# A convolution block and a chunked selective scan: softplus summed on TensorE, step sizes routed through memory, and a new order of the work

### Which function is being tuned?

```python
xc = jax.nn.silu(conv3x3(xc) + conv_b)                       # DN = 192 channels
xs = stack([x0, x1, x0[:, :, ::-1], x1[:, :, ::-1]])         # by rows, by columns, both reversed
x_dbl = einsum("bkdl,kcd->bkcl", xs, x_proj_w)               # gives dts (6), B (16), C (16)
delta = softplus(einsum("bkrl,kdr->bkdl", dts, dt_w) + dt_b)
def step(h, inp):                                            # 16 states a channel
    dA = exp(d_l[..., None] * A)
    h = h * dA + (d_l * u_l)[..., None] * B_l
    y = einsum('bkdn,bkn->bkd', h, C_l)
y = layernorm(y0 + y1 + y2 + y3) * silu(z) @ out_proj_w
```

### What was edited?

1. **Softplus.** Before, log(1 + y) for y = exp(-|x|) was the smaller of a shifted logarithm and the product y * (1 + 5y/6)^-0.6. Now it is exp(-(|x| + 0.265 log(1 + 0.288 y) + 0.455 log(1 + 0.931 y))). ScalarE takes the two logarithms, TensorE adds the three terms in `pp` with diagonal weights `minus` (three matmuls of 128x512, `exponent`, "m" in `PP`, lag 3), and ScalarE takes the exponential from there (`small_part`). GpSimd's `product` and VectorE's `lesser` are gone.
2. **Step sizes by way of memory.** `both_halves` writes the 128 rows to `dlx` in memory, waits for that, and reads them back once for each state group: 5 transfers in place of 16. `dl` has another layout.
3. **C in fewer transfers.** `c_out` writes in 4 in place of 16; `c_rows` reads 8 a phase in place of 16, each for both halves of a pair of steps, in pieces of 1 KB in place of 4 KB.
4. **Convolution results** go to `pre`, which shares the buffer of `ye1`, and only the silu after them writes `u` and waits for it.
5. **New tables.** Order and steps of the users of `pp`, the diagonals, the chains and the transfers move; `pp` has 33 users a tile in place of 27.

```diff
+CD = (2, 2, 2, WPS, NG, MG, WPX)
-PP = [("cen", 1), ("var", 1), ("s10", 0), ("yf1", -1), ("d02", 0), ("ymean", -1), ("s11", 0), ("d10", 0),
-      ("xin0", 1), ("xin1", 1), ("yvar", -1), ("s12", 0), ("d11", 0), ("cv0", 1), ("cv1", 1), ("d12", 0),
-      ("xd0", 1), ("s00", 1), ("yout", -1), ("s01", 1), ("d00", 1), ("xd1", 1), ("z0", 1), ("z1", 1), ("yf0", 0),
-      ("s02", 1), ("d01", 1)]
+PP = [("d01", 0), ("cen", 1), ("m02", 0), ("var", 1), ("s10", 0), ("yf1", -1), ("d02", 0), ("m10", 0),
+      ("ymean", -1), ("xin0", 1), ("s11", 0), ("d10", 0), ("m11", 0), ("xin1", 1), ("yvar", -1), ("s12", 0),
+      ("d11", 0), ("cv0", 1), ("m12", 0), ("cv1", 1), ("d12", 0), ("xd0", 1), ("s00", 1), ("yout", -1),
+      ("m00", 1), ("z0", 1), ("z1", 1), ("s01", 1), ("d00", 1), ("m01", 1), ("xd1", 1), ("yf0", 0), ("s02", 1)]
-CHAINS = [(4, 1, 0), (11, 1, 1), (18, 1, 2), (32, 0, 0), (39, 0, 1), (46, 0, 2)]
-DUT = {12: (0, 1, 0), 20: (0, 1, 1), 25: (0, 1, 2), 40: (1, 0, 0), 47: (1, 0, 1), 7: (0, 0, 2)}
-L_LOG, L_PROD, L_MIN, L_U = 1, 2, 5, 5
-BUILD = {18: (0, 0), 19: (0, 2), 20: (0, 1), 21: (0, 3), 22: (1, 0), 23: (1, 2), 24: (1, 1), 25: (1, 3)}
+CHAINS = [(5, 1, 0), (12, 1, 1), (19, 1, 2), (33, 0, 0), (40, 0, 1), (47, 0, 2)]
+DUT = {13: (0, 1, 0), 20: (0, 1, 1), 27: (0, 1, 2), 41: (1, 0, 0), 0: (0, 0, 1), 7: (0, 0, 2)}
+L_LOG, L_SUM, L_U = 1, 3, 5
+BUILD = {19: (0, 0), 20: (0, 2), 21: (0, 1), 22: (0, 3), 24: (1, 0), 25: (1, 2), 26: (1, 1), 27: (1, 3)}
...
                 def both_halves(T, f, j):
-                    sp.wait_ge(reset_done, chain(T, f, j) + 1)
-                    for h in range(2):
-                        for e in range(2):
-                            top = JB * h + JC * e
-                            for g in range(NG):
-                                sp.dma_start(dl[JC * g:JC * g + JC, 2 * j + e, h, :],
-                                             dd[top:top + JC, 0, :]).then_inc(dl_in[j], 16)
+                    c = chain(T, f, j)
+                    sp.wait_ge(reset_done, c + 1)
+                    sp.dma_start(dlx[f, j], dd[:, 0, :]).then_inc(dl_out, 16)
+                    sp.wait_ge(dl_out, c * 16 + 16)
+                    for g in range(NG):
+                        sp.dma_start(dl[JC * g:JC * g + JC, j, :, :],
+                                     dlx[f, j].rearrange("(x c) t -> c x t", c=JC)).then_inc(dl_in[j], 16)
...
+                def c_rows(T, f, h):
...
                     if later(phase):
-                        sp.wait_ge(hc_done, phase * SPP + (LAST_STEP[h] + s + 1 - SPP))
+                        sp.wait_ge(hc_done, phase * SPP + (LAST_STEP[h] + 2 - SPP))
                     for g in range(NG):
-                        sp.dma_start(cc[JC * g:JC * g + JC, h, s, :],
-                                     cd[f, h, g, s].rearrange("w m t -> (w m t)").partition_broadcast(JC)
-                                     ).then_inc(cc_in[h][s], 16)
+                        src = cd[f, h].rearrange("s w g m t -> g (s w) (m t)")[g]
+                        sp.dma_start(cc[JC * g:JC * g + JC, h, :, :].rearrange("p s (w x) -> p (s w) x", w=WPS),
+                                     src.unsqueeze(0).broadcast_to([JC, TW, MG * WPX])).then_inc(cc_in[h], 16)
...
                 def step_size(T, f, j):
-                    c = chain(T, f, j)
-                    pool.wait_ge(sp_min, c + 1)
-                    if j > 0:
-                        pool.wait_ge(dl_in[j - 1], (T * 2 + f + 1) * DUPS)
-                    elif later(T * 2 + f):
-                        pool.wait_ge(dl_in[NJ - 1], (T * 2 + f) * DUPS)
+                    pool.wait_ge(pp_read, summed_by(T, f, j) + 1)
+                    if later(chain(T, f, j)):
+                        pool.wait_ge(dl_out, chain(T, f, j) * 16)
                     nc.gpsimd.tensor_tensor(dd[:, 0, :], sp_r[:], sp_y[:], ALU.add).then_inc(dl_done, 1)
...
+                def exponent(b, T, f, j):
+                    free_bank(b, f"m{f}{j}")
+                    pe.wait_ge(sp_act, chain(T, f, j) + 1)
+                    for i, part in enumerate((sp_a, sp_w, sp_v)):
+                        last = nc.tensor.matmul(pp[:], minus[:, i, :], part[:], start=i == 0, stop=i == 2)
+                    last.then_inc(pp_ready, 1)
...
                 def logarithms(T, f, j):
-                    c = chain(T, f, j)
-                    act.wait_ge(sp_exp, c + 1)
-                    nc.scalar.activation(sp_w[:], sp_y[:], ACT.Ln, scale=SP_B, bias=ones[:, 0:1]).then_inc(sp_ln, 1)
-                    nc.scalar.activation(sp_a[:], sp_y[:], ACT.Ln, bias=ones_up[:, 0:1])
-                    act.wait_ge(sp_ln, c + 1)
-                    nc.scalar.activation(sp_w[:], sp_w[:], ACT.Exp, scale=-SP_P).then_inc(sp_act, 1)
+                    act.wait_ge(sp_exp, chain(T, f, j) + 1)
+                    nc.scalar.activation(sp_w[:], sp_y[:], ACT.Ln, scale=SP_B[0], bias=ones[:, 0:1])
+                    nc.scalar.activation(sp_v[:], sp_y[:], ACT.Ln, scale=SP_B[1], bias=ones[:, 0:1]).then_inc(sp_act, 1)
+                def small_part(b, T, f, j):
+                    act.wait_ge(pp_ready, uses_before(b, f"m{f}{j}") + 1)
+                    nc.scalar.activation(sp_y[:], pp[:], ACT.Exp).then_inc(pp_read, 1)
...
                 def conv_silu(b):
                     act.wait_ge(pp_read, uses_before(b, "cv1") + 1)
-                    nc.scalar.activation(u[:], u[:], ACT.Silu).then_inc(u_done, 1)
+                    if has(b) and later(b + 1):
+                        act.wait_ge(hd_done, chain(b, 1, NJ - 1) + 1)
+                        act.wait_ge(ysum_done, (b * UNITS + PHASE_J.index(NJC - 1)) * 2 + 2)
+                    nc.scalar.activation(u[:], pre, ACT.Silu).then_inc(u_done, 1)
```

More of the change, by code:

```diff
@@ L1191, in front @@
                         steps_of(b, f, j)
+                    for T, f, j in chains_at(b, p, L_SUM):
+                        exponent(b, T, f, j)
                     if p in DUT:
@@ L1268, in conv_out @@
                     js = (0, 1) if part == 0 else (2,)
-                    if has(b) and later(b + 1):
-                        act.wait_ge(hd_done, chain(b, 1, js[-1]) + 1)
-                        act.wait_ge(ysum_done, (b * UNITS + PHASE_J.index(2 * js[-1] + 1)) * 2 + 2)
                     for i, j in enumerate(js):
                         rows = slice(JB * i, JB * i + JB)
-                        nc.scalar.activation(u[0:JB, j, :], pp[rows, :], ACT.Identity, bias=cbias[rows, part:part + 1])
-                        last = nc.scalar.activation(u[JB:128, j, :], rev(pp[rows, :], TOK), ACT.Identity,
+                        nc.scalar.activation(pre[0:JB, j, :], pp[rows, :], ACT.Identity, bias=cbias[rows, part:part + 1])
+                        last = nc.scalar.activation(pre[JB:128, j, :], rev(pp[rows, :], TOK), ACT.Identity,
                                                     bias=cbias[rows, part:part + 1])
@@ L1506, in body @@
                                 output(b)
-                        for T, f, j in chains_at(b, p, L_MIN):
-                            lesser(T, f, j)
                         if has(b):
```

90 lines of the change are left out of this document (43 added, 47 removed).

### Where does the old version spend its time?

How to read it: one execution, slowest core, us unless ns; L and a number is a source line. 1 busy time by engine, 2 the same in 40 slices (tenths; PEclk the granted TensorE clock), 3 DMA queues, 4 the chain that set the end, 5 groups by cost and what they waited for, 6 DMA issues and landing times.

```text
span 33556.8 us, 1070858 instructions
## 1 busy us (share of the span) xinstructions
PE 27452.2 (82%) x430430; PEld 10649.3 (32%) x430430; DVE 29993.4 (89%) x19623; ACT 23359.4 (70%) x37239; POOL 27851.2 (83%) x14461
## 2 busy tenths in 40 slices
PE   8998788888888888888888888888888888888887
PEld 2332333333333333333333333333333333333333
DVE  7887899999999999999999999999999999999998
ACT  4555677777777777777777777777777777777776
POOL 0000899999999999999999999999999999999998
PEclk9999999999999999999999999999999999999999
DMA  3333333333333333333333333333333333333333
GB/s 86 81 84 75 77 83 81 83 82 82 83 81 84 80 84 80 83 80 83 82 83 82 82 83 82 83 80 84 81 84 81 83 81 83 80 83 82 82 83 74
DMA packets 3326943, 2745.29 MB, mean 82 GB/s; under 512 B 2442000, under 2 KB 2442128, under 8 KB 3301456
## 3 DMA queue, kind: packets, MB, share of 16 engines
q1 hardware_dynamic: 3314400, 2603.52, 34.6%
q0 software_dynamic: 8560, 77.41, 0.6%
HBM read 1092.58 MB, written 141.30 MB: 37 GB/s over the span
## 4 chain that ended last, share of the span: by engine, by line
DVE 26%; issue 23%; POOL 14%; PE 14%; ACT 8%; SPq 4%; DVEq 1%; DMA 1%; POOLq 0%; ACTq 0%
DVE state L1459 17%; POOL state L934 10%; DVE dg L1449 6%; PE dbu L1034 5%; ACT state L1247 3%; PE yb L1056 3%; SPq L818 2%; DVE sp_y L1464 2%; POOL sp_y L939 2%; PE pp L1105 2%; PE pp L1114 1%; PE pp L1125 1%; POOL dd L949 1%; SPq L797 1%; ACT ye L1342 1%
## 5 line engine op out<-in xcount | busy, mean ns | idle before, releaser
L934 POOL TENSOR_TENSOR state<-state,cc 128x1024 f32<-128x1024 f32 x9408 | 22542.1, 2416 | 1940.5 <-DVE state L1459 1855.5
L1459 DVE TENSOR_TENSOR_SCAN state<-state,dbu 128x1024 f32<-128x1024 f32 x9408 | 21052.9, 2268 | 2414.2 <-PE dbu L1034 2377.4
L1034 PE MATMUL dbu<-dg,du_t 64*32 64x256 f32 x301056 | 10876.5, 398 | 4538.5 <-DVE state L1459 4200.7
L1247 ACT ACTIVATE state<-dl,a_neg 128x512 f32<-128x512 f32 x18816 | 12148.6, 711 | 421.5 <-DMA dl<-dd 409.0
L1034 PEld LDWEIGHTS dbu<-dg,du_t 64*32 64x32 f32 x301056 | 5136.4, 109 | 10523.2 <-issue 9644.3
L1056 PE MATMUL yb<-state,mask 128*32 128x256 f32 x75264 | 6333.1, 410 | 244.1 <-ACT ye L1342 239.9
L1449 DVE TENSOR_TENSOR dg<-b_t,mask_q 128x1024 f32<-128x1024 f32 x3136 | 3735.3, 1191 | 0.0
L1314 ACT ACTIVATE sp_a<-pp 128x512 f32<-128x512 f32 x1176 | 704.2, 599 | 3436.9 <-PE pp L1125 3319.1
L1056 PEld LDWEIGHTS yb<-state,mask 128*32 128x32 f32 x75264 | 1511.6, 110 | 4384.2 <-issue 3554.2
L1464 DVE SCALAR_TENSOR_TENSOR sp_y<-sp_y,sp_a 128x512 f32<-128x512 f32 x1176 | 2467.5, 2098 | 308.0 <-POOL sp_y L939 307.9
L230 POOL DMA_DIRECT2D act_d<-acted x32 | 16.3, 509 | 3211.0 <-DVE mixed L490 2904.4
(11 more groups left out here) (165 smaller groups left out, 24340.5 us busy)
## 6 DMA issues: line engine op xcount, KB each, us to landing
dl<-dd SPq DMA_DIRECT2D x18816, 64.0 KB, 2.0
cc<-cd SPq DMA_DIRECT2D x6272, 128.0 KB, 2.9
shifted<-in_x SPq DMA_DIRECT2D x384, 392.0 KB, 12.5
xs<-ye SPq DMA_DIRECT2D x1176, 112.0 KB, 3.0
cd<-xd SPq DMA_DIRECT2D x6272, 4.0 KB
xs<-ye SPq DMA_DIRECT2D x588, 128.0 KB, 2.8
image<-in_x SPq DMA_DIRECT2D x32, 1176.0 KB, 24.4
act_d<-acted POOLq DMA_DIRECT2D x32, 1176.0 KB, 9.2
```

Of the source, the lines that this page charges most:

```text
L934: nc.gpsimd.tensor_tensor(its, its, cc[:, h, s, :], ALU.mult).then_inc(hc_done, 1)
L1034: last = nc.tensor.matmul(dst[:, :, TQ * e:TQ * e + TQ], du_t[its, j, col:col + JC], dg[its, h, 2 * k + s, MG * TQ * g:MG * TQ * g + MG * ...
L1247: nc.scalar.activation(state[:, slot, :, m * WPX:m * WPX + WPX].rearrange("p (q k) t -> p q k t", k=2), by_place(dl[:, J, h, :]), ACT.Exp, ...
L1459: nc.vector.tensor_tensor_scan(its, its, dbu[p % 2][:], 0.0, ALU.mult, ALU.add).then_inc(scan_done, 1)
```

### How long did it take before?

| what | value |
|---|---|
| median of 3 runs | 33564.85 us (33558.28 to 33576.92) |
| profiled execution | 33558.54 us |
| its span | 33556.8 us |
| mean granted TensorE clock | 0.958 |
| TensorE busy | 27452.2 us (82%) |
| VectorE busy | 29993.4 us (89%) |
| ScalarE busy | 23359.4 us (70%) |
| GpSimd busy | 27851.2 us (83%) |
| the core's DMA engines | 82 GB/s over the span |

### Faster or slower?

New time over old: 0.9828, so faster.

| | before | changed |
|---|---|---|
| median | 33561.57 us (33549.15 to 33576.92, 4 runs) | 32988.23 us (32962.54 to 33008.37, 4 runs) |
| ratio to before, 95% interval | 1 | **0.9828** (0.9816 to 0.984) |
| span of the profiled execution | 33556.8 us | 33003.0 us |
| a tile | 153.5 us | 150.8 us |

The change saves 1.7%. I had forecast 4.1%: 7.1 us a tile, where 2.7 came. The time stands outside the forecast's own range (144 to 149 us a tile) and inside the one given for 8 in 10 (31440 to 33150 us).

A forecast was written before the change was run, and what follows sets the result against it. VectorE, GpSimd and TensorE share the bound, through the loop from scan to inputs to scan. Stretches of 43.4, 30.7, 39.3 and 32.0 us plus 1.0 make 146.4 a tile, 7.1 less: 32170 us; 8 in 10, 31440 to 33150.

The forecast's parts named there:

- 139.5 - 12.6 = 126.9: VectorE's busy us a tile: 139.5 before, less 12.6 for the six `lesser` removed, nothing added, leaves 126.9.
- the rule x - 1.1: In a bare step, x us of extra TensorE work delays a scan by x - 1.1 us.
- stands between diagonals: 0.7: Steps 19 to 27: the exponent sum of 22, between VectorE's diagonals, makes VectorE wait only 0.7 us.
- The first rival: Whole tile: the sums hide and GpSimd sets the pace; 143.5 us a tile, 31598 us; chance 0.22.
- The second rival: Six more ScalarE reads hold TensorE by 0.8 us each; 151.2 us a tile, 33110 us; chance 0.12.
- the bank `pp` now has one user in each step.: TensorE's schedule: no two users of `pp` share a step; ScalarE's reads of all six sums cost 1.0 us.
- stretch B: Steps 19 to 27 of a tile: forecast 30.7 us, of which 0.7 is waiting.
- I take no cost: C's rows in 256 KB transfers land in 8.7 us at most, within four GpSimd products (9.4 us): no cost.
- That stays: 1.7: Turn of TensorE's loop: the standstill of 3.14 us and slower inputs behind it still cost 1.7 us.
- priced at nothing: SyncE's queue: step sizes through memory take 9.5 us against 14.6, sooner by 5 us, counted as no gain.
- A: Steps 4 to 18 of a tile: forecast 43.4 us, of which 8.7 are VectorE's waits.
- D: Step 43 to step 3 of the next tile: forecast 32.0 us, with 1.7 for the turn and 1.6 for sums.

The follow-up runs named there:

- C fine: Changed kernel with C's rows in 128 KB transfers again, step sizes still by way of memory: 0.9753 of the kernel before, tile 149.6 us.

### Where the prediction was right, and where it failed

**Right in kind, too large in size: VectorE's and GpSimd's loss of work.** Removing the second approximation was worth 8.4 us. GpSimd fell by the forecast 10 us. VectorE fell by 11.0, from 139.6 to 128.6, where I wrote 12.6: this term is 1.7 of the 4.4 us that are missing. The step that failed is "139.5 - 12.6 = 126.9", which takes the other operations' share as fixed. VectorE's operations overlap a little, a scan of 2.27 us having 2.19 to the next start, and only where the next one does not wait. Added up one by one they fell by 12.1 us a tile (144.6 to 132.5), and 0.4 of what is missing there is 48 scans of 2275 ns in place of 2268. The overlap fell from 5.0 to 3.9, as VectorE waits 21 times a tile where it waited 11 times. Without the sums it waits 14 times and is busy for 127.7.

**Right: the price of the sums.** Three matmuls take 2.77 us, 15.9 us of TensorE a tile for 16.6. The waits written behind the six (2.5, 2.7, 0.7, 2.2, 1.6 for two, 1.0 for their hand-offs) come to 10.7 us; with and without sums the tile differs by 10.8. That they agree so well is partly luck, for the spread was less right, and some of these waits were written for a sum and its neighbour together. Steps 9, 16 and 37 cost 2.5, 2.5 and 2.2, as the rule x - 1.1 gave. The sum of 22 "stands between diagonals: 0.7" and made step 23 longer by 2.5. That of 43 cost nothing. That of 2 made steps 3 and 4 longer by 1.4 and 0.6, while step 0, at the turn, and step 7 are shorter with the sums than without, by 1.0 and 0.7.

**Right in the main: what bounds it now.** VectorE waits 22 us a tile, behind the steps named and, with 2.4 and 3.0 us, also behind the sum of 22 and at the turn. TensorE is not level with GpSimd but fuller, 137.8 against 131.7 us. The first rival (sums that hide, GpSimd in the lead) fell with the kernel that kept one matmul of three. The sentence on that rival named a page: the Trainium skill ("Trainium Kernel Development and Optimization", Performance Expectations) calls matmul busy time a bad metric for how close a kernel is to roofline. As a guide to what bounds this schedule it served well: 10.5 us of that busy time were worth 8.6.

**The second rival's number came nearest, without its mechanism.** "Hand-offs eat most" gave 151.2 us a tile and 33110 us, with a chance of 0.12, and 150.8 and 32988 were measured. It had six sums each holding TensorE for a read by ScalarE. TensorE waits for ScalarE in front of a matmul into `pp` for 2.6 us a tile now, under the 5 named as its sign, and it waited 4.5 before; of that only 1.0 is in front of a sum.

**Failed: "the bank `pp` now has one user in each step."** That is what I read from the tables, and I priced hand-offs at 1.0 us for the sums alone. A bank with one user in each step still has a reader that can be a step late. Behind step 18's variance comes VectorE's `scale_y` at 20, and the step matmul of 19 stands 2.37 us for it: 1.0 us of the tile by the run that moved it. The sum of 22 stands 1.02 us for four reads of 0.68 us; its place was worth 0.8. So stretch B has 3.3 us of waits where I wrote 0.7. I had looked for hand-offs behind the sums and not behind the operations that the new order moved in front of them.

**Failed: "I take no cost" for C's rows.** I asked only whether GpSimd gets them in time. It does. They were dear in another place, the turn of TensorE's loop: 1.3 us a tile. TensorE there waits for a packet of instructions, and with coarse C that packet lands later (see the last section).

**Failed: "That stays: 1.7" for the turn.** Step 0 takes 6.4 us where 3.3 are VectorE's work: 3.1. With C fine it is 1.9, which is near the 1.7; so this is the same miss as the last, seen from TensorE.

**Failed, with no effect on the sum that a run shows: SyncE "priced at nothing".** The way through memory is worth 5.4 us a tile in the new order: 2.6 because C's rows are late without it, 2.3 at the turn, 0.6 in step 47. In the old order it was not tried. I named a late SyncE as "the bad end" and did not see that the second transfer edit is what keeps it away.

In sum: of the 4.4 us that are missing, 1.7 are VectorE's own work and 2.8 its waits (1.4 more in A, 2.6 more in B, less the 1.0 and 0.1 that I had too much in hand-offs and D; the figures are rounded). The 1.4 in A are the sum of step 2: VectorE waits 1.3 us before scan 4 and 0.5 before scan 5, where the forecast had put 1.6 for the sums of 43 and 2 into D. In D the turn took 1.4 more than written and the two sums nothing, so that the total hid two errors. The runs that mended the named places gave back 1.0, 0.8 and 1.3; I tried nothing for the 1.4 in A. One sum was off by itself: with 3.15 us for each of the six sums the forecast is 148.7, not 148.5.

### What carries over to other kernels?

When work moves onto an engine with little to spare, price each bank or buffer by its *reader*: for each write in the new order, find when the last reader of what lay there ends, on whichever engine. And ask of a cheaper way to issue transfers two things apart: whose issue time it frees, and what else has to land at that time (here the instructions of the loop's next turn). One edit can have either sign by what stands beside it: C in fewer transfers gave 1.6 points with direct step sizes and took 0.8 with those by way of memory.
